# New engine orders, PSUM banks and engine choices in a three-stage transformer block, with GpSimd waits behind VectorE normalisations

**Trace summary.** The page is one execution under the profiler, slowest core; times in us unless marked ns, Lnnn a source line. Parts: engine busy times, 40 slices in busy tenths (PEclk is TensorE's granted clock), DMA queues, the critical chain, the costliest instruction groups (busy, mean ns, idle before and its releaser), DMA issues.

```text
span 89.0 us, 2613 instructions; the slowest of 8 cores (88.5 to 89.0 us)
## 1 busy us (share of the span) xinstructions
PE 77.7 (87%) x1053; PEld 56.4 (63%) x1053; DVE 72.2 (81%) x257; ACT 61.5 (69%) x120; POOL 34.1 (38%) x62
## 2 busy tenths in 40 slices
PE   4967989999998683999999999989999999999920
PEld 1335766987985342665585667465669899889610
DVE  4468997999999978998991779869778999879960
ACT  6376689666765979888989999895452864257410
POOL 4540416003332256859585493958500311000030
PEclk9999999999999999999999999999999999999985
DMA  1899200000000000000000000000000000000032
GB/s 31 157 224 305 79 4 7 0 0 0 0 11 0 0 0 0 0 11 0 0 7 0 0 0 7 0 7 4 0 0 7 0 0 0 0 7 0 0 135 101
DMA packets 1964, 2.46 MB, mean 28 GB/s; under 512 B 224, under 2 KB 1600, under 8 KB 1952
## 3 DMA queue, kind: packets, MB, share of 16 engines
q1 hardware_dynamic: 1952, 2.29, 9.4%
HBM read 1.77 MB, written 0.52 MB: 26 GB/s over the span
## 4 chain that ended last, share of the span: by engine, by line
PE 50%; DVE 33%; DMA 6%; SPq 3%; POOL 2%; issue 2%
PE ps L531 30%; PE ps L299 16%; DMA x_sb<-inputs 6%; DVE hl L249 5%; DVE xn_sb L100 5%; DVE ff_zg L238 2%; DVE ff_zs_sb L239 2%; DVE ff_zs_sb L242 2%; DVE ql L441 2%; PE ps L303 1%; PE ps L322 1%; POOL ff_rs L119 1%; DVE ff_ze L230 1%; DVE ff_lg L218 1%; PE ps L535 1%
## 5 line engine op out<-in xcount | busy, mean ns | idle before, releaser
L499 ACT ACTIVATE G<-ps 128x1024 f32<-128x1024 f32 x16 | 15.9, 1033 | 1.9 <-PE ps L531 1.9
L119 POOL TENSOR_TENSOR ff_rs<-ff_ve,neg_half 128x2 f32<-128x2 f32 x8 | 6.1, 760 | 18.6 <-DVE ff_ve L92 18.6
L521 POOL TENSOR_SCALAR_AFFINE_SELECT G<-G 128x512 f32<-128x512 f32 x16 | 9.9, 634 | 4.7 <-ACT G L499 4.7
L290 POOL TENSOR_TENSOR x_sb<-x_sb,y_sb 128x256 f32<-128x256 f32 x5 | 3.6, 724 | 21.1 <-ACT y_sb L278 21.1
L275 ACT ACTIVATE hh<-ps 128x512 f16<-128x512 f32 x16 | 9.3, 599 | 2.3 <-PE ps L299 2.0
L249 DVE SCALAR_TENSOR_TENSOR hl<-ps,hh 128x512 f16<-128x512 f32 x16 | 10.6, 684 | 0.2
L299 PE MATMUL ps<-w2h,hh 128*128 128x155 f16 x64 | 10.1, 231 | 0.0
L531 PE MATMUL ps<-G,vf 128*32 128x256 f32 x128 | 10.1, 385 | 0.0
L299 PE MATMUL ps<-w2l,hh 128*128 128x155 f16 x64 | 10.1, 231 | 0.0
L521 POOL TENSOR_SCALAR_AFFINE_SELECT G_last<-G_last 128x1024 f32<-128x1024 f32 x8 | 8.7, 1092 | 1.2 <-ACT G_last L499 1.1
L499 ACT ACTIVATE G_last<-ps 128x1024 f32<-128x1024 f32 x8 | 7.8, 1036 | 1.0 <-PE ps L531 0.9
(11 more groups left out here) (135 smaller groups left out, 218.3 us busy)
## 6 DMA issues: line engine op xcount, KB each, us to landing
x_sb<-inputs SPq DMA_DIRECT2D x4, 128.0 KB, 3.6
out_x<-x_sb SPq DMA_DIRECT2D x4, 128.0 KB, 1.9
aw_in<-inputs SPq DMA_DIRECT2D x1, 384.0 KB, 5.2
second_in<-inputs SPq DMA_DIRECT2D x1, 320.0 KB, 5.4
stack_in<-inputs SPq DMA_DIRECT2D x1, 192.0 KB, 4.6
first_in<-inputs SPq DMA_DIRECT2D x1, 144.0 KB, 3.2
first_in<-inputs SPq DMA_DIRECT2D x1, 128.0 KB, 4.4
stack_in<-inputs SPq DMA_DIRECT2D x1, 48.0 KB, 4.8
```

The costliest lines, as they stand in the source:

```text
L119: e.tensor_tensor(self.rs[:, s, :], self.ve[:, s, :], self.m.neg_half[:, :], ALU.pow).then_inc(self.rstd, 1)
L290: e.tensor_tensor(xs, xs, self.y_sb[:, s, :], ALU.add).then_inc(self.done_pool, 1)
L499: e.activation(self.squared(b, part, pair), self.score_pair(b, part, pair), ACT.Square, bias=1.0, scale=0.25 / (WS * WS)).then_inc(self.sq ...
L521: e.affine_select(out=g, in_=g, compare_op=ALU.is_ge, fill=0.0, base=0, pattern=[[0, blocks], [1, P]], channel_multiplier=-1).then_inc(sel ...
```

**Starting point.**

| what | value |
|---|---|
| time, median of 3 runs | 90.98 us (90.67 to 91.05) |
| profiled execution, its own time | 90.67 us |
| its span on the slowest core | 89.0 us (cores: 88.5 to 89.0) |
| granted TensorE clock, by core | 0.983 to 1.0 |
| TensorE matmul busy | 77.7 us, 87% of the span |
| VectorE busy | 72.2 us, 81% |
| ScalarE busy | 61.5 us, 69% |
| GpSimd busy | 34.1 us, 38% |
| chain that ended last | TensorE 50%, VectorE 33%, DMA 6% |

**Computes.**

```
def layernorm(x): return (x - mean(x)) / sqrt(var(x) + 1e-5)

def mole(x, W, b, A, Bm, Rw):           # 3 experts of rank 8
    gates = softmax(x @ Rw)             # per token
    z = einsum('bsd,edr->ebsr', x, A) * gates
    return x @ W + b + einsum('ebsr,erh->bsh', z, Bm) / 8

def ffn(x): return mole(relu(mole(x, W1, b1, A1, B1, R1)), W2, b2, A2, B2, R2)   # 128 -> 512 -> 128

def attention(x):                       # 16 heads, q and k of 16, v of 8
    q, k, v = heads(x @ Wq), heads(x @ Wk), heads(x @ Wv)
    A = tril(phi(q) @ phi(k).T)         # phi(q).phi(k) = 1 + s/4 + (s/4)**2 / 2, s = q.k
    z = 1 / (row sums of A + 1e-12)
    return merge((A @ v) * z) @ Wo

x = x + 0.5 * ffn(layernorm(x))         # x: 32 x 256 x 128, float32
x = x + attention(layernorm(x))
x = x + 0.5 * ffn(layernorm(x))
```

**Change tried.** All five lists of instructions are in a new order, most PSUM banks are others, and some pieces are on another engine: the norms of item 2 in `ff1` and item 1 in `att` change places between ScalarE and VectorE, the last residual of `ff1` goes from GpSimd to VectorE, two more of the eight `sums` copies go from ScalarE to VectorE, and item 1 replaces item 2 as the one that GpSimd finishes in `ff2`. GpSimd gets five waits for a norm of VectorE (`ff1.xn`, `att.xn`, `ff2.xn`) ahead of the instruction that comes next in its list. The functions that make the instructions are not touched. The order in which TensorE takes the parts of the scores, and the item that closes the program (3 before, 2 after), differ too.

```diff
         ff2 = FeedForward(nc, ctx, "ff2", m, [[(1, 0), (1, 1)], [(2, 0), (1, 2)], [(2, 1), (1, 3)], [(2, 2)], [(2, 3)]], {
-            "xT": [1, 3, 3, 3], "hidden": [[3, 0], [1, 4], [5, 0], [3, 4]],
-            "y": [2, 1, 7, 0], "gates": {0: 0}, "zsT1": [4, 0, 4, 6], "zsT2": [3, 3, 4, 1]})
+            "xT": [6, 7, 4, 1], "hidden": [[4, 6], [5, 0], [1, 0], [4, 5]],
+            "y": [6, 7, 1, 2], "gates": {0: 1}, "zsT1": [1, 1, 2, 2], "zsT2": [3, 3, 7, 7]})
...
@@ GpSimd
+            pool.wait_ge(ff1.xn, 1)
+            triangle()
             pool.wait_ge(ff1.variance, 3)
             f1.rstd(2)
...
             f1.residual(2)
-            pool.wait_ge(ff1.y_read, 4)
-            f1.residual(3)
+            pool.wait_ge(att.squares, 1)
+            a.mask(0, 0, 1)
+            pool.wait_ge(att.squares, 2)
+            a.mask(0, 0, 0)
             pool.wait_ge(att.variance, 3)
             a.rstd(2)
-            pool.wait_ge(att.squares, 2)
-            a.mask(0, 2, 0)
             pool.wait_ge(att.squares, 4)
-            a.mask(0, 1, 0)
+            pool.wait_ge(att.xn, 1)
             a.mask(0, 2, 1)
...
             a.rstd(3)
-            triangle()
+            pool.wait_ge(att.squares, 7)
+            pool.wait_ge(att.xn, 2)
+            a.mask(1, 1, 1)
             a.mask(0, 1, 1)
...
             pool.wait_ge(ff2.variance, 1)
             f2.rstd(0)
             pool.wait_ge(att.squares, 18)
-            a.mask(2, 1, 1)
+            pool.wait_ge(ff2.xn, 1)
+            a.mask(2, 0, 0)
...
             f2.rstd(1)
-            pool.wait_ge(att.squares, 22)
-            a.mask(3, 1, 0)
-            a.mask(3, 1, 1)
-            pool.wait_ge(att.squares, 23)
+            pool.wait_ge(att.squares, 24)
+            pool.wait_ge(ff2.xn, 2)
+            a.mask(3, 0, 0)
             a.mask(3, 0, 1)
...
@@ VectorE, the end of the list
+            f2.h_lo(3, 1)
+            dve.wait_ge(ff2.h_hi, 7)
             f2.h_lo(2, 0)
-            dve.wait_ge(ff2.h_hi, 6)
+            dve.wait_ge(ff2.h_hi, 8)
             f2.h_lo(2, 1)
-            dve.wait_ge(ff2.h_hi, 7)
-            f2.h_lo(3, 0)
             dve.wait_ge(ff2.z2_ps, 3)
+            f2.logits(4)
+            dve.wait_ge(ff2.exps, 4)
+            f2.gates(4)
+            dve.wait_ge(ff2.z2_ps, 4)
             f2.logits(3)
-            dve.wait_ge(ff2.h_hi, 8)
-            f2.h_lo(3, 1)
-            dve.wait_ge(ff2.exps, 4)
-            f2.gates(3)
-            dve.wait_ge(ff2.z2_ps, 4)
-            f2.logits(4)
-            dve.wait_ge(ff2.y_ps, 1)
-            f2.residual(1)
-            dve.wait_ge(ff2.exps, 5)
-            f2.gates(4)
             dve.wait_ge(ff2.y_ps, 2)
             f2.residual(0)
+            dve.wait_ge(ff2.exps, 5)
+            f2.gates(3)
+            dve.wait_ge(ff2.y_ps, 3)
+            f2.residual(3)
             dve.wait_ge(ff2.zsT_ps, 8)
-            f2.zsT(2, 3)
+            f2.zsT(2, 2)
             dve.wait_ge(ff2.y_ps, 4)
-            f2.residual(3)
+            f2.residual(2)
```

More of the change, by code:

```diff
@@ L929, in _ @@
             f1.h_lo(0, 1)
+            dve.wait_ge(ff1.rstd, 4)
+            f1.shift(3)
             dve.wait_ge(ff1.xT_hi, 3)
             f1.xT_lo(2)
-            dve.wait_ge(ff1.h_hi, 3)
+            dve.wait_ge(ff1.h_hi, 4)
             f1.h_lo(1, 0)
+            f1.h_lo(1, 1)
             dve.wait_ge(ff1.z1_ps, 3)
             f1.logits(1)
-            dve.wait_ge(ff1.h_hi, 4)
-            f1.h_lo(1, 1)
+            dve.wait_ge(ff1.xT_hi, 4)
+            f1.xT_lo(3)
             dve.wait_ge(ff1.exps, 2)
             f1.gates(1)
-            dve.wait_ge(ff1.xT_hi, 4)
-            f1.xT_lo(3)
+            dve.wait_ge(ff1.z2_ps, 2)
+            f1.logits(2)
             low_part(m.b2s[LOW, :], m.b2s[LOW, :], stack2_in[LOW, :], row_scale[LOW, 1:2], b2_made)
[L943 to L946, removed]
             dve.wait_ge(ff1.exps, 3)
             f1.gates(2)
+            low_part(m.awl[:, :], m.awh[:, :], aw_in[:, :], WS, aw_made)
             dve.wait_ge(ff1.done_pool, 1)
@@ L996, in _ @@
             a.q_hi(1, 1)
+            dve.wait_ge(att.rstd, 3)
+            a.norm(2)
+            dve.wait_ge(att.v_hi, 2)
+            a.v_full(1)
+            dve.wait_ge(att.q_hi_dve, 2)
+            a.q_rest(1, 1)
+            a.stats(3)
             dve.wait_ge(att.xT_hi, 3)
             a.xT_lo(2)
[L999 to L1003, removed]
+            a.v_lo(1)
             dve.wait_ge(att.stats, 4)
             a.mean_var(3)
[L1006 to L1012, removed]
+            dve.wait_ge(att.q_ps, 3)
             a.q_hi(2, 0)
@@ L1020, in _ @@
             a.q_rest(2, 1)
+            dve.wait_ge(att.k_hi_act, 3)
+            a.k_rest(2)
+            dve.wait_ge(att.sums_ps, 4)
+            a.sums(0, 1)
             dve.wait_ge(att.xT_hi, 4)
@@ L1024, in _ @@
             a.normalise(0)
-            dve.wait_ge(att.sums_ps, 6)
-            a.sums(1, 0)
+            dve.wait_ge(att.v_full_act, 1)
+            a.v_lo(2)
             dve.wait_ge(att.k_hi_act, 4)
             a.k_rest(3)
-            dve.wait_ge(att.q_ps, 4)
             a.q_hi(3, 0)
@@ L1032, in _ @@
             a.q_rest(3, 0)
-            dve.wait_ge(att.yT_hi, 1)
             a.yT_lo(0)
+            dve.wait_ge(att.sums_ps, 8)
+            a.sums(1, 0)
+            a.sums(1, 1)
             dve.wait_ge(att.q_hi_act, 3)
@@ L1046, in _ @@
             a.normalise(1)
-            dve.wait_ge(att.sums_ps, 10)
-            a.sums(2, 0)
             dve.wait_ge(ff2.rstd, 1)
             f2.norm(0)
+            dve.wait_ge(att.sums_ps, 10)
+            a.sums(2, 1)
             dve.wait_ge(att.yT_hi, 2)
             a.yT_lo(1)
+            dve.wait_ge(att.v_full_act, 2)
+            a.v_lo(3)
             dve.wait_ge(att.out_ps, 2)
@@ L1059, in _ @@
             dve.wait_ge(att.sums_ps, 12)
-            a.sums(2, 1)
-            dve.wait_ge(att.v_full_act, 2)
-            a.v_lo(3)
+            a.sums(2, 0)
             dve.wait_ge(ff2.rstd, 2)
             f2.norm(1)
+            dve.wait_ge(att.sums_ps, 14)
+            a.sums(3, 1)
             dve.wait_ge(ff2.xT_hi, 1)
             f2.xT_lo(0)
-            dve.wait_ge(att.ytok_ps, 3)
-            a.normalise(2)
             dve.wait_ge(ff2.xT_hi, 2)
@@ L1072, in _ @@
             f2.logits(0)
+            a.normalise(2)
+            dve.wait_ge(ff2.exps, 1)
+            f2.gates(0)
             dve.wait_ge(att.yT_hi, 3)
             a.yT_lo(2)
-            dve.wait_ge(ff2.exps, 1)
-            f2.gates(0)
+            dve.wait_ge(att.ytok_ps, 4)
+            a.normalise(3)
             dve.wait_ge(att.out_ps, 3)
@@ L1100, in _ @@
             f2.mean_var(3)
-            dve.wait_ge(ff2.h_hi, 3)
-            f2.h_lo(0, 1)
-            dve.wait_ge(ff2.xT_hi, 3)
-            f2.xT_lo(2)
+            dve.wait_ge(ff2.rstd, 3)
+            f2.shift(2)
+            dve.wait_ge(ff2.h_hi, 2)
+            f2.h_lo(0, 0)
             dve.wait_ge(ff2.rstd, 4)
             f2.norm(3)
+            dve.wait_ge(ff2.h_hi, 3)
+            f2.h_lo(1, 0)
             dve.wait_ge(ff2.h_hi, 4)
             f2.h_lo(1, 1)
+            dve.wait_ge(ff2.xT_hi, 3)
@@ L1109, in _ @@
+            f2.xT_lo(3)
+            dve.wait_ge(ff2.xT_hi, 4)
+            f2.xT_lo(2)
             dve.wait_ge(ff2.z1_ps, 3)
+            f2.logits(2)
+            dve.wait_ge(ff2.z1_ps, 4)
             f2.logits(1)
-            dve.wait_ge(ff2.xT_hi, 4)
-            f2.xT_lo(3)
             dve.wait_ge(ff2.exps, 2)
+            f2.gates(2)
+            dve.wait_ge(ff2.exps, 3)
             f2.gates(1)
-            dve.wait_ge(ff2.z2_ps, 2)
-            f2.logits(2)
-            dve.wait_ge(ff2.exps, 3)
@@ L1165, in _ @@
             act.activation(m.w1h[:, 256:512], first_in[:, FW + 256:FW + 512], ACT.Copy, scale=WS).then_inc(w1_hi, 1)
+            act.wait_ge(ff1.xT_ps, 1)
+            f1.xT_hi(0)
+            act.wait_ge(consts, 11)
+            act.wait_ge(stack1_there, 16)
+            act.activation(m.b1s[:, :], stack1_in[:, :], ACT.Identity, scale=row_scale[:, 0:1]).then_inc(b1_hi, 1)
             act.wait_ge(ff1.xT_ps, 2)
             f1.xT_hi(1)
-            act.wait_ge(stack1_there, 16)
-            act.activation(m.b1s[:, :], stack1_in[:, :], ACT.Identity, scale=row_scale[:, 0:1]).then_inc(b1_hi, 1)
             act.wait_ge(ff1.logits, 1)
             f1.exps(0)
-            zero_values(0)
             act.wait_ge(second_there, 16)
@@ L1176, in _ @@
             f1.zsT(1, 0)
-            act.wait_ge(ff1.shift, 2)
-            f1.norm(2)
             act.wait_ge(ff1.zsT_ps, 2)
@@ L1182, in _ @@
             f1.h_hi(0, 0)
-            act.wait_ge(ff1.h_ps, 2)
+            act.wait_ge(ff1.h_ps, 3)
             f1.h_hi(0, 1)
+            act.wait_ge(ff1.h_ps, 4)
+            f1.h_hi(1, 1)
             act.wait_ge(ff1.xT_ps, 3)
             f1.xT_hi(2)
-            act.wait_ge(ff1.h_ps, 4)
             f1.h_hi(1, 0)
-            act.wait_ge(ff1.shift, 3)
```

(331 more changed lines are left out.)

372 lines of the change are left out of this document (160 added, 212 removed).

**Predicted.** TensorE's matmuls were taken to bound the kernel; 90.98 - 1.2 + 0.15 + 0.2 + 0.3 to 0.6 gave about 90.5 us, and filled idle time made 90.3 us likeliest, in 8 cases of 10 between 88.9 and 91.8 us.

**Effect.** New time over old: 1.0063, so slower.

The changed kernel takes 91.69 us in the median of 8 runs against 91.04 us for the kernel before. The ratio is 1.0063, with a 95% interval of 1.0036 to 1.0089: it is slower by 0.6%.

The account below looks back on a forecast made before the run.

Parts of the forecast that it names:

- The first step of the forecast: TensorE's matmuls bound the kernel from about 16 to 84 us; an order can win only TensorE's idle time.
- the shorter norms: VectorE norm pairs kept apart from GpSimd's masks by new waits: 1.2 us counted as gained.
- later masks: GpSimd masks that start later, needed by head sums several microseconds afterwards: 0.1 to 0.2 us lost, 0.15 in the sum.
- three pieces that VectorE takes over: Work moved to VectorE, pieces of about 0.4 us each: 0.2 us lost in all.
- the tail: Next-to-last item's gate chain now precedes the closing item's logits: 1.5 to 1.8 us, about 0.9 hidden; 0.3 to 0.6 summed.
- The last touch: Rest of the order fills a little TensorE idle time between 24 and 40 us: from about 90.5 to 90.3 us.
- the collision: Norm pairs beside masks take 1.44, 1.38 and 1.22 us instead of 0.59: 2.27 us excess on the chain ending last.
- The way to the other side: Held-back masks make ScalarE, TensorE and attention's banks wait, tail's 0.6 us stays: 91.8 us; slower by over 0.5%: 0.28.

**Why the prediction was wrong.**

The forecast was 90.3 us, slightly faster; the kernel became 0.6% slower, 91.69 us against 91.04. The time lay on the other side of the kernel before, near the upper end of the range (88.9 to 91.8 us).

**The main cause: TensorE's clock fell, behind two idle stretches that lie close together in the new order.** In the changed kernel TensorE stood idle for 1.23 us and, after 0.8 us of matmuls, for 0.61 us, ahead of two groups of work in the first part of attention. On six of eight cores the granted clock then went to 0.50 (1.2 GHz) and came back 3 to 4 us later; those cores took 1.15 to 1.6 us longer over this part than the two whose clock stayed at 1.00. With nothing changed but 13 matmuls of zeros in those stretches, the clock stayed at 1.00 on all cores and the kernel ran at 0.9938 (0.9899 to 0.9977) of the kernel before, instead of 1.0063. So 1.1 us of the changed kernel's time is the clock, and without it the change is a gain of 0.6 us. Both stretches were filled at once, so whether one alone would have let the clock fall is not shown. The Trainium skill (TensorE: Matmul & The Clock Gate, "A second HAM failure mode: psum-queue depth-cycling") tells of short idle spells between groups of matmuls that make the clock swing between its two levels. This trace agrees as far as one swing goes, 1.00 to 0.50 and back behind idle spells of 1.23 and 0.61 us, and the first of them is also a wait for PSUM banks.

**The step that failed: the sum had no term for the clock.** The first step of the forecast, that TensorE bounds the kernel and an order can only win its idle time, was right, but it took an idle stretch to cost its own length. The sum then added up a gain of 1.2 us from the shorter norms and losses of 0.15 us for later masks, 0.2 us for three pieces that VectorE takes over, and 0.3 to 0.6 us in the tail, to 90.4 to 90.7 us. What the runs showed in place of the missing term is 1.1 us. Without it the sum was near, as the kernel with the stretches filled stands at 0.9938 x 90.98 = 90.4 us, but that is luck as far as is known: no run confirmed the 1.2, the 0.15 or the 0.2 us by itself. The last touch, that the rest of the order fills some of TensorE's idle time between 24 and 40 us, did not come true: matmuls were busy for 12.85 of those 16 us before and for 12.40 after, on a core that kept its clock. The profile of one core would not have given the time either: two cores took 87.9 and 88.1 us, but the slowest of eight counts. In six other timed executions, of 91.42 to 92.07 us, between two and five cores ended at 89.2 us or later.

**Norms beside masks: the size of the collision was right, its worth was not.** Pairs of norms of 1.44, 1.38 and 1.22 us were forecast to become 0.6 us each, and did. The step from there, that this is worth 1.2 us, less 0.1 to 0.2 us for later masks, does not hold for the norms alone. With three such waits, and nothing else, put into the kernel before, the norms shortened just so and the kernel became slower (1.0064, 1.0040 to 1.0088). Its trace shows why: head sums waited 1.32 and 0.58 us for masks, where 0.15 us had been counted against them, and a mask that had moved blocked another VectorE instruction for 0.9 us. The five waits of this kind taken out of the changed kernel made it slower by 1.0363 / 1.0063 - 1 = 3%, and by about 2.2 us even on cores whose clock held. So the waits and the order have to be judged together, and the forecast priced the waits by the order that the change took away.

**The tail.** A gate chain that had been hidden was forecast to come between the last low part and the closing item. The forecast worked this out as 1.5 to 1.8 us less 0.9, so 0.6 us or more, and then took 0.3 to 0.6 us into the sum without a reason. On a core with the whole clock that stretch took 4.27 us instead of 3.55, 0.72 us more. But half of this only moved: the low parts ahead of it took 0.37 us less, as the logits no longer lie among them, so that counted from the first of the last low parts the tail is longer by 0.35 us (6.75 for 6.40). Nor is the exchange in VectorE's list shown to be the cause. With the logits moved back ahead of the last low part the kernel was no faster (1.0107, 1.0044 to 1.0170), since TensorE had not finished their product and VectorE waited 0.50 us. What sets the 0.35 us was not isolated.

**The way to the other side** was given as 91.8 us: masks held back behind norms stop ScalarE, TensorE and the banks. That the time came close to it is chance. In the changed kernel TensorE waited for no mask over 0.2 us; it waited for a bank that ScalarE, at work without a break, had not read yet, and then paid with its clock.

Open stays why two cores with the same idle stretches kept the clock. It is not when in the program they came: one core that kept it and one that lost it reached the transposes behind the second stretch at the same 36.76 us of their spans.

**What to carry to other kernels.**

Where a new order gives TensorE two idle spells close together, read the granted clock behind them on every core before adding up waits; some matmuls of zeros in a free bank, shorter than the wait they lie in, started no real matmul later here and gave back 1.1 us. Price a wait that keeps two engines apart together with the order around it: here the same idea cost 0.6% in one order and saved 3% in the other. With eight cores the time is that of the slowest, so look at all spans.

**What the runs showed of the hardware.**

- A VectorE instruction of two elements per partition that starts beside a mask ends with the mask. In the changed kernel the addition to the variance began at 35.16 us and took 0.59 us, to 35.75, while a mask ran from 35.09 to 35.73 us; it began again at 39.79 us and took 0.66 us, to 40.45, while a mask ran from 39.34 to 40.43 us. Alone it takes 0.17 us. The Trainium skill (SBUF — State Buffer, "SBUF: two separate sides") calls the port pair of the two engines an exclusive lock, which whichever instruction starts first holds to its end, as far as the VectorE instruction is of a kind that uses the pair; these numbers agree.
- Not all of VectorE is exposed: the statistics of a norm (0.47 us for a pair at 38.48 us, beside a mask) and copies from PSUM took their usual time.
- The clock fell on six of eight cores after a longest single gap of 1.23 us, while one gap of 1.34 us before item 2's transposes, in the kernel before, left it at 1.00 on all cores.
